# Shift rows of the first attention made per chunk in the token stage, with the first unit's operands loaded there

## What was changed

The token stage now makes the shift rows of each chunk itself: the products that sum squares stand between the chunk's value products, in the order keys, queries, context queries; VectorE keeps the largest key square so far in the batch and multiplies, ScalarE takes the root, and VectorE makes the rows early in the next chunk. A token's bound thus takes the largest key of its batch up to its own chunk. SyncE stores the rows chunk by chunk, and after the second chunk loads the operands of the first context unit, after the third those of the first unit over own keys. The stage `sh0` is gone; its flags are made at the end of the token stage. Where a flag is set, the exact shifts load the first unit's row again. Attention's units go through batch 0 first, so that the first unit of all needs only two chunks. The declarations of buffers and semaphores, and the same `[]` argument of the second attention, are left out here.

```diff
@@ -464,6 +465,9 @@
                         sp.dma_start(source[3].rearrange("g b h (a t) -> (g b) (h a) t", a=QT)[bass.ds(n, 1)].rearrange("n r t -> (n r) t"),
                                      rows[:]).then_inc(rows_stored, 16)
                     sp.wait_ge(rows_stored, START + 16 * TURNS)
+                    for k, (used, n) in enumerate(first_units):
+                        sp.dma_start(used.q[SROW:SK], used.shifts_of(n)).then_inc(reloaded, 16)
+                    sp.wait_ge(reloaded, 16 * len(first_units))
                 when_flagged(sp, body)
 
             @block.tensor
...
@@ -571,6 +584,18 @@
                             sp.dma_start(chunk_of(scr[n] if zz is None else scr[n][zz], i), part[:, z]).then_inc(stored, 16)
                     wait_alone(sp, s.sp_passed, dve_free, i * NF + r.n + NF)
                     sp.dma_start(values_of(scr["VS"], i), v[:]).then_inc(stored, 16)
+
+                def store_rows(i):
+                    sp.wait_ge(rows_done, i + 1)
+                    for n in range(2):
+                        for g in range(HG):
+                            sp.dma_start(scr["M"][n][g, i // QC, :, i % QC * CH:(i % QC + 1) * CH], rows[g * D:g * D + HPG, n, :]).then_inc(rows_stored, 16)
+
+                def load_unit(seg, n, chunks):
+                    sp.wait_ge(stored, START + NST * chunks)
+                    sp.wait_ge(rows_stored, 16 * 2 * HG * chunks)
+                    seg.load_operands(sp, scr, n)
+                    seg.load_shifts(sp, n)
 
                 load(0)
                 for z in range(2):
@@ -581,17 +606,38 @@
                 for z in range(2, 4):
                     sp.wait_ge(wl_done, z - 1)
                     sp.dma_start(w32[:, z % 2], rearranged_weight(io[names[z]])).then_inc(w_loaded[z % 2], 16)
+                sp.wait_ge(key_row_set, 1)
+                for seg in segments:
+                    sp.dma_start(seg.k[SROW:SK].rearrange("r c h n -> r (c h) n"),
+                                 key_row[:].to_broadcast([1, HPG * seg.kt * P // CH, CH])).then_inc(seg.row_set, 16)
                 for i in range(0, NX - 1):
-                    wait_alone(sp, s.sp_passed, s.xn_ready, START + (i + 1) * TT)
+                    sp.wait_ge(s.xn_ready, START + (i + 1) * TT)
                     load(i + 1)
                     stores(i)
+                    store_rows(i)
+                    if QC - 1 <= i < QC - 1 + len(first_units):
+                        load_unit(*first_units[i - QC + 1], i + 1)
                 stores(NX - 1)
+                store_rows(NX - 1)
                 sp.wait_ge(stored, START + NST * NX)
+                sp.wait_ge(rows_stored, 16 * 2 * HG * NX)
+                for seg in segments:
+                    sp.wait_ge(seg.row_set, 16)
 
             @block.tensor
             def _(pe):
                 for started in (tr_done, grp_done, norm_done,):
                     pe.sem_inc(started, START)
+                def norms(i, k):
+
+                    z = NORM_ORDER[k]
+                    pe.wait_ge(sq_done, START + i * 3 * CT + CT * (z + 1))
+                    if 3 * i + k >= 2:
+                        pe.wait_ge(norm_read, 3 * i + k - 1)
+                    for j in range(CT):
+                        mm = pe.matmul(norm[j * D:(j + 1) * D, (3 * i + k) % 2, :], const["headsum"][:], sq[:, z, j, :], start=True, stop=True)
+                    mm.then_inc(norm_done, 1)
+
                 for i in range(0, NX):
                     pe.wait_ge(s.xn_ready, START + i * TT + TT)
                     for g, (kind, z, j) in enumerate(r.groups):
@@ -612,13 +658,14 @@
                         else:
                             mm = split_product(pe, out, tiles(xh, c), tiles(xl, c), tiles(wh[:, z]), tiles(wl[:, z]), CT)
                         mm.then_inc(grp_done, 1)
-                    for z in range(3):
-                        pe.wait_ge(sq_done, START + i * 3 * CT + CT * (z + 1))
-                        if z == 2:
-                            pe.wait_ge(norm_read, 3 * i + 1)
-                        for j in range(CT):
-                            mm = pe.matmul(norm[j * D:(j + 1) * D, z % 2, :], const["headsum"][:], sq[:, z, j, :], start=True, stop=True)
-                        mm.then_inc(norm_done, 1)
+                        if (kind, j) == ("v", 0):
+                            norms(i, 0)
+                        if (kind, j) == ("v", 1):
+                            norms(i, 1)
+                            norms(i, 2)
+                pe.wait_ge(top_done, 2)
+                pe.wait_ge(norm_read, 3 * NX)
+                pe.matmul(norm[0:1, 1, 0:2], const["ones"][:, 0:1], over[:], start=True, stop=True).then_inc(votes_done, 1)
 
             @block.scalar
             def _(act):
@@ -647,6 +694,13 @@
                             act.wait_ge(sq_done, START + i * 3 * CT)
                         act.wait_ge(grp_done, START + i * NP + g - CT + 1)
                         act.activation(kh[:, z, j, :], ring[:, g % RING, :], ACT.Identity, bias=bcol_s[:, z, j:j + 1]).then_inc(hi_done, 1)
+                    root_of_bounds(i)
+
+                def root_of_bounds(i):
+                    act.wait_ge(norm_read, 3 * i + 3)
+                    if i:
+                        act.wait_ge(rows_done, i)
+                    act.activation(root_b, prod, ACT.Sqrt).then_inc(root_done, 1)
 
                 root(0)
                 split(0)
...
@@ -696,12 +751,22 @@
                         bank = ring[:, g % RING, :]
                         if first and j == 0 and (kind, z) != ("t", 0) and z < 3:
                             split(z + 1)
+                        if (kind, z, j) == ("k", 0, 0) and not first:
+                            shifts(i - 1)
                         if (kind, z, j) == ("k", NORM_AT, 0) and not last:
                             normalise(i + 1)
                         if kind == "v":
                             dve.wait_ge(grp_done, START + i * NP + g - CT + 1)
                             dve.scalar_tensor_tensor(out=v[:, :, j, :], in0=by_group(bank), scalar=1.0 / WS, in1=by_group(brow[:]),
                                                      op0=ALU.mult, op1=ALU.add).then_inc(dve_free, 1)
+                            if j == 0:
+                                own_keys(i)
+                            elif j == 1:
+                                bounds(i, 0)
+                                bounds(i, 1)
+                            elif j == 3:
+                                dve.wait_ge(norm_read, 3 * i + 3)
+                                dve.tensor_reduce(top[:, :, i:i + 1], prod, AX.X, ALU.max).then_inc(own_max_done, 1)
                             continue
                         dve.wait_ge(hi_done, i * NHI + g + 1)
                         if kind == "t":
@@ -709,13 +774,32 @@
                         else:
                             dve.scalar_tensor_tensor(out=kl[:, z, j, :], in0=bank, scalar=bcol_s[:, z, j:j + 1],
                                                      in1=kh[:, z, j, :], op0=ALU.add, op1=ALU.subtract).then_inc(dve_free, 1)
-                    for z in range(3):
-                        dve.wait_ge(norm_done, START + 3 * i + z + 1)
-                        if z == 1:
-                            dve.tensor_reduce(kmax[:, bass.ds(i, 1)], norm[:, 1, :], AX.X, ALU.max).then_inc(norm_read, 1)
-                        else:
-                            dve.tensor_copy(q2[:, z // 2, bass.ds(i * CH, CH)], norm[:, 0, :]).then_inc(norm_read, 1)
-
+
+                def own_keys(i):
+
+                    dve.wait_ge(norm_done, START + 3 * i + 1)
+                    dve.tensor_reduce(kmax[:, i:i + 1], norm[:, 3 * i % 2, :], AX.X, ALU.max).then_inc(norm_read, 1)
+                    dve.wait_ge(norm_read, 3 * i + 1)
+                    dve.tensor_reduce(kmax_so_far[:, i // QC:i // QC + 1], kmax[:, i // QC * QC:i + 1], AX.X, ALU.max).then_inc(own_max_done, 1)
+
+                def bounds(i, n):
+
+                    of_keys = kmax_ctx if n else kmax_so_far
+                    dve.wait_ge(norm_done, START + 3 * i + n + 2)
+                    dve.wait_ge(own_max_done, 2 * i + 1)
+                    if i:
+                        dve.wait_ge(root_done, i)
+                    dve.tensor_scalar(prod[:, n, :], norm[:, (3 * i + n + 1) % 2, :], of_keys[:, i // QC:i // QC + 1], None, ALU.mult).then_inc(norm_read, 1)
+
+                def shifts(i):
+
+                    dve.wait_ge(root_done, i + 1)
+                    if i:
+                        dve.wait_ge(rows_stored, 16 * 2 * HG * i)
+                    dve.tensor_scalar(rows[:], root_b, -1.0 / SHIFT, -SHIFT_MAX, ALU.mult, ALU.max).then_inc(rows_done, 1)
+
+                dve.tensor_reduce(kmax_ctx[:], const["kmax_ctx"][:, 0, :].rearrange("h (b c) -> h b c", b=B), AX.X, ALU.max).then_inc(ctx_max_done, 1)
+                dve.wait_ge(ctx_max_done, 1)
                 normalise(0)
                 split(0)
```

(52 more changed lines are left out.)

## The program it belongs to

```python
def _L0_xattn_ref(x, cross_input, Wk, bk, Wq, bq, Wv, bv, Wck, bck, Wcq, bcq, Wcv, bcv, Wp, bp):
    ...
    q = _heads(x @ Wq + bq)
    k = _heads(x @ Wk + bk)
    v = _heads(x @ Wv + bv)
    att = jnp.einsum('bhqd,bhkd->bhqk', q, k) * scale
    causal = jnp.tril(jnp.ones((T, T), bool))
    att = jnp.where(causal[None, None], att, -jnp.inf)
    y = jnp.einsum('bhqk,bhkd->bhqd', jax.nn.softmax(att, axis=-1), v)
    qc = _heads(x @ Wcq + bcq)
    kc = _heads(cross_input @ Wck + bck)
    vc = _heads(cross_input @ Wcv + bcv)
    attc = jnp.einsum('bhqd,bhkd->bhqk', qc, kc) * scale
    y = y + jnp.einsum('bhqk,bhkd->bhqd', jax.nn.softmax(attc, axis=-1), vc)
    y = y.transpose(0, 2, 1, 3).reshape(x.shape[0], T, C)
    return y @ Wp + bp
...
x = x + _L0_xattn_ref(_layernorm(x, axis=-1), ctx_512, ...)
x = x + _L0_ffn_ref(_layernorm(x, axis=-1), ...)
x = x + _L1_xattn_ref(_layernorm(x, axis=-1), ctx_512, ctx_512, ...)
x = x + _L1_ffn_ref(_layernorm(x, axis=-1), L1_ffn_rhs)
```

## Baseline

| what | value |
|---|---|
| median of 3 runs | 2299.95 us (2298.06 to 2305.44) |
| the profiled execution: its own time, its span | 2304.66 us, 2302.9 us |
| PE busy (TensorE) | 2076.9 us, 90% |
| DVE busy (VectorE) | 1609.9 us, 70% |
| ACT busy (ScalarE) | 1415.6 us, 61% |
| token stage's last product taken up, first score of attention | 417.75 us, 455.74 us |

### One profiled run, no edit

One profiled execution on the slowest core, in us unless ns is written; L12 is line 12 of the kernel. 1 busy time (PEld: TensorE's weight loads), 2 busy tenths in 40 slices (PEclk: granted clock), 3 DMA queues, 4 the chain that ended last, 5 costly groups with the idle time before them and its releaser, 6 DMA issues. The chain is left out here.

```text
span 2302.9 us, 51395 instructions
## 1 busy us (share of the span) xinstructions
PE 2076.9 (90%) x22252; PEld 892.5 (39%) x22252; DVE 1609.9 (70%) x1928; ACT 1415.6 (61%) x1691; POOL 225.4 (10%) x238
## 2 busy tenths in 40 slices
PE   6996999399999999999769898999669999999986
PEld 3443444134443444443334444444324334434332
DVE  4555544399999999999745333331359999999967
ACT  3222322199999999999632212121169999999935
POOL 2332222000000000000012120201000000000003
PEclk9998999699999999999979999999879999999998
DMA  5556432434044044031043101000152222243031
GB/s 164 201 193 205 146 110 92 123 76 96 14 107 107 12 98 107 27 83 48 30 137 109 55 19 55 19 19 19 56 122 62 69 58 49 48 123 70 11 119 73
DMA packets 158078, 191.89 MB, mean 83 GB/s; under 512 B 17577, under 2 KB 120241, under 8 KB 156818
## 3 DMA queue, kind: packets, MB, share of 16 engines
q1 hardware_dynamic: 157842, 188.50, 29.0%
HBM read 116.89 MB, written 71.50 MB: 82 GB/s over the span
## 5 line engine op out<-in xcount | busy, mean ns | idle before, releaser
L1015 ACT ACTIVATE att_pt<-att_sc 128x1024 f32<-128x1024 f32 (+1 forms) x1216 | 1097.8, 1043 | 30.5 <-PE att_sc L922 20.4
L1042 DVE TENSOR_TENSOR att_acc<-att_acc,att_pt 128x1024 f32<-128x1024 f32 (+3 forms) x816 | 893.7, 1155 | 16.2 <-ACT att_pt L1015 16.2
L918 PE MATMUL att_sc<-keys_ctx_q,keys_ctx_k 97*32 97x512 f16 x8192 | 548.3, 382 | 53.4 <-DMA keys_ctx_q<-M 47.7
L936 PE MATMUL att_po<-att_pt,keys_ctx_v 128*32 128x512 f32 x4096 | 529.1, 592 | 0.0
L918 PEld LDWEIGHTS att_sc<-keys_ctx_q,keys_ctx_k 97*32 97x32 f16 x8192 | 211.6, 96 | 499.6 <-issue 268.2
L936 PEld LDWEIGHTS att_po<-att_pt,keys_ctx_v 128*32 128x32 f32 x4096 | 123.5, 110 | 100.5 <-issue 0.6
L1042 DVE TENSOR_TENSOR att_acc<-att_pt 128x1024 f32<-128x1024 f32 (+1 forms) x96 | 108.9, 1175 | 74.5 <-ACT att_pt L1015 74.5
L947 PE MATMUL att_pden<-att_pt,const_ones 128*32 128x256 f32 x1600 | 125.1, 388 | 0.0
L1503 DVE TENSOR_TENSOR ffn_htl<-ffn_h,ffn_hth 128x512 f16<-128x512 f32 x64 | 48.5, 765 | 100.6 <-POOL ffn_hth L1434 100.6
L1508 DVE SCALAR_TENSOR_TENSOR ffn_tmp<-ffn_main,ffn_b 128x512 f32<-128x512 f32 x16 | 11.1, 691 | 130.1 <-PE ffn_main L163 130.1
L1370 ACT ACTIVATE ffn_h<-ffn_main,ffn_b 128x512 f32<-128x512 f32 x64 | 43.7, 687 | 91.9 <-PE ffn_main L163 84.1
(11 more groups left out here) (238 smaller groups left out, 2663.1 us busy)
## 6 DMA issues: line engine op xcount, KB each, us to landing
VC<-ctx_v SPq DMA_DIRECT2D x16, 1024.0 KB, 4.2
keys_ctx_v<-VC SPq DMA_DIRECT2D x16, 1024.0 KB, 8.1
keys_ctx_k<-KH SPq DMA_DIRECT2D x32, 384.0 KB, 9.6
KH<-ctx_kh SPq DMA_DIRECT2D x16, 512.0 KB, 3.0
KL<-ctx_kl SPq DMA_DIRECT2D x16, 512.0 KB, 4.1
keys_ctx_q<-QH SPq DMA_DIRECT2D x64, 128.0 KB, 9.7
ffn_w<-in_L_ffn_W_dram SPq DMA_DIRECT2D x8, 1024.0 KB, 5.8
keys_ctx_k<-KL SPq DMA_DIRECT2D x16, 384.0 KB, 9.3
```

Of the source, the lines that this page charges most:

```text
L918: mm = pe.matmul(sc[keys, 2 * (u % SLOTS) + h, cut:CH], seg.k[:, kt // TT, head, kt % TT * P + band * D:kt % TT * P + (band + 1) * D], seg ...
L936: mm = pe.matmul(po[part, cut:CH], seg.v[:, kt, part], exps(i)[:, h, cut:CH], start=first, stop=last, skip_group_check=True)
L1015: act.activation(exps(i)[:, 2 * pair:2 * pair + 2, cut:CH], sc[:, 2 * (u % SLOTS):2 * (u % SLOTS) + 2, cut:CH], ACT.Exp, scale=EXP_SCALE). ...
L1042: dve.tensor_tensor(a[:, heads, cut:CH], other[:, heads, cut:CH], p[:, heads, cut:CH], ALU.add).then_inc(add_done, 1)
```

## Expected

The prediction took SyncE's queue to hold attention's start, with row stores behind the operands' traffic. 19 us saved less a 6 us token-stage stall is 13, giving 2287 us, between 2278 and 2295 in 8 of 10 cases.

## Timing with the edit

The edit saved 0.79% of the run time.

The kernel takes 2282.6 us (median of 4 runs, 2280.24 to 2285.1) against 2299.92 us (median of the kernel before's 4 runs): a ratio of 0.9921, 95% interval 0.9899 to 0.9942, 17.3 us less. The profiled execution after took 2280.24 us itself, span 2278.3 us, and is the fastest of its four; the one before took 2304.66 us, 4.7 us above its median.

The account below looks back on a forecast made before the run.

Parts of the forecast that it names:

- SyncE's queue: Between the token stage's last product and attention's first score: row stores wait behind 3.3 MB of operands, holding the 38 us.
- The term for the new stretch: From the last product to the first score: 19 us instead of 38, so 19 us come off the path.
- The give-back in the token stage: Third chunk: x behind the first unit's operands starts the normalisation 10 us late; a TensorE stall of 6 us.
- Chunk ends counted as even: At the token stage's chunk ends: norm products and VectorE's extra operations count as even.
- The sum: Whole kernel: 19 us off the path less a 6 us stall is 13, giving 2287 us.
- both large terms: Before attention's first score, 19 us off the path; in the token stage, a 6 us stall given back.

## Afterwards

### Why the prediction was right, and where its terms were off

The main cause: attention's first score waited for the last shift rows, and these were held at both ends. They were made late, in a stage of their own, and their stores stood in SyncE's queue behind 3.3 MB of operands. With the rows made chunk by chunk in the token stage and the operands loaded there, the stretch from the last value store's issue to the first score fell from 37.2 to 13.2 us. Taken apart at the end of the row stores' issue, it reads:

| kernel | value store to last row store issued | from there to first score | together |
|---|---|---|---|
| before | 20.5 us | 16.7 us | 37.2 us |
| rows made per chunk, operands loaded late | 13.9 us | 16.4 us | 30.3 us |
| operands loaded early, shift stage kept | 16.1 us | 10.8 us | 26.9 us |
| both | 5.1 us | 8.1 us | 13.2 us |

The two things that the issue of the row stores waited for, in the timeline of the kernel before, are the rows, written until 432.99, and the loads ahead in SyncE's program, issued until 433.98:

```profile
430.64 2.35 DVE L389 TENSOR_SCALAR sh_rows<-sh_root 128x2048 f16<-128x2048 f32 x2
...
433.01 0.97 SPq L751 DMA_DIRECT2D keys_ctx_q<-QL  x1
434.02 5.00 SPq L424 DMA_DIRECT2D M<-sh_rows  x8
```

- **What held the start.** The prediction put the 38 us between the token stage's last product and the first score down to SyncE's queue. The runs bear this out in part. With the shift stage kept and only the operands loaded early the kernel took 10.6 us less, so the queue held the start; but the stretch fell by 10.3 us of 24.0 only, since the shift stage's arithmetic held the row stores nearly as long, and this the prediction left out. With the rows made per chunk and the operands still loaded late, the first score came at 450.9 us (455.7 before) and the time stayed where it was (ratio 0.9995). The two parts together shorten the stretch by 24.0 us, more than 6.9 and 10.3 added up: each removes one of the two things that the issue of the row stores waits for, and the later one sets it. The first unit's shift rows, too, are loaded early only in the kernel with both parts (below).
- **What the operands ahead cost.** With operands ahead of the rows it is 16.4 or 16.7 us from the last issue to the first score, without them 10.8: they hold the start for 5.6 to 5.9 us more. The Trainium skill (DMA: Bandwidth & Descriptors, "Two DMAs through the same engine are not ordered") says that descriptors in one queue of one DMA engine start in order; the traces agree in so far as nothing that waited for the small stores went on before the large loads were through: before the change the traffic fell away near 445.5 us, and SyncE's next transfer was issued at 453.53.
- **The late load of the shift rows.** Where the first unit's shift rows aren't loaded in the token stage, SyncE loads them (8 KB) when it enters attention, and the first score comes 2.1 to 2.2 us behind the issue: 453.53 and 455.74 before the change, 442.54 and 444.72 with the operands alone loaded early. With the whole change there is none, and the score comes 0.3 us after the other engines enter attention. The Trainium skill (DMA: Bandwidth & Descriptors, "Anatomy of one DMA — SWDGE (gpsimd) path") states a fixed cost of about 2.0 us for a transfer issued by GpSimd, most of it completion; this load is issued by SyncE, and its 2.1 to 2.2 us are of the same size.
- **The term for the new stretch**, from the last product's take-up to the first score, forecast at 19 us, measured 14.0. The copy, maxima and shifts took 2.9 us where 4 were written, the eight stores 3.0 where 5.0 were (I took the length seen before the change, for stores of 16 KB right behind 13 loads; these were of 4 KB, with no operand loads ahead), landing and flag blocks 8.1 where 10 were. All three erred the same way, so the gain here was 24 us (38.0 to 14.0) and not 19.
- **The give-back in the token stage**, forecast at 6 us, was about as far off: 1.2 us (1.3 and 1.7 in the two other traces with these loads). The forecast was that the loads for the first unit, ahead of the fourth chunk's x in SyncE's program, make x late and stall TensorE. And x did come late, but by 4.0 us and not 10: the second chunk's row stores took 2.6 us and not 5, the operands went out from 332.6 and not 337.5, and x was there at 354.8 where I had 361. Of these 4.0 us TensorE, groups ahead, lost 1.0 waiting at the third norm product. With x loaded ahead of the operands the chunk went from 48.2 to 47.04 us.
- **Chunk ends counted as even** (the norm products and VectorE's new operations there were forecast to cost nothing). Nearly: chunks without the wait take 47.04 us, 47.3 before. The last chunk's norm products now stand ahead of its last value products. From the issue of the value bias to the last value store the stage takes 195.7 us, 193.8 before; 1.2 of that is the wait for x.
- **The sum.** 24 less 1.9 in the token stage and 0.9 in the first attention, which takes 691.6 instead of 690.7 us, leaves 21 us in the traces where 13 were forecast. The timed runs gave 17.3, and 17.7 when repeated (15 to 21 by the interval). So the forecast of 2287 us was 4 us from the time, and nearer than its terms were: both large terms erred to the same side, by 5 us each, and that the timed gain is 4 us smaller than that of the traces is luck for the forecast. The 0.9 us in attention appears in each kernel that makes the rows per chunk, and not with the operands alone loaded early. It is not due to the order of attention's units: with the old order put back the first attention took 691.6 us as well. Its cause is open.
- **What isn't settled.** 3 to 4 us lie between the traces and the timed medians. Two traces of the changed kernel differ by 2.8 us at the first score and by 3.7 us behind attention, where its chunks take 116.5 or 119.4 us at a granted clock of 0.99 or 0.96; each other kernel has one trace. Behind attention the seven traces take 1153.4 to 1158.7 us, 1156.4 before the change and 1156.0 in the mean of the five traces with rows made per chunk, so a fixed cost of the change there isn't seen. Chance of this size can make the difference, but that it does wasn't shown.

### What to carry to other kernels

When a stage begins with one small transfer, look at what stands ahead of it in the queue and at when its data is made: cutting one of the two alone brought 0 to 11 us here, both brought 17. Prefetched operands belong behind the loads that the running stage still needs, not ahead. A wait in a helper engine costs the bound engine only what exceeds its lead: here 4.0, 4.2 and 4.6 us of late x became 1.0, 1.2 and 1.5 us of TensorE's waiting.

### What the runs showed of the hardware that was not expected

The eight row stores took SyncE 5.00 us to issue in the kernel before, where 13 loads of 3.3 MB had just been issued and each store had 16 KB. With the rows made per chunk (4 KB each) and the same loads ahead they took 2.77 us, so the loads alone aren't the reason. With the shift stage kept and the loads gone from there (16 KB each) they took 2.76 us, so the size alone isn't either. With neither they took 2.64 to 3.01 us. Only the case with both took 5.00; why isn't shown.

The same program, on the same inputs, ran the same 566 matmuls of a chunk in 116.5 us at a granted clock of 0.99 and in 119.4 us at 0.96. A difference of 3 us between two single traces in such stages says nothing of an edit made 900 us earlier.
